# A two-layer graph attention block: logits by fp32 transposes instead of bf16 matmuls, with stages moved by one or two places

**Trace summary.** The page is one execution under the profiler, slowest core; times in us unless marked ns, Lnnn a source line. Parts: engine busy times, 40 slices in busy tenths (PEclk is TensorE's granted clock), DMA queues, the critical chain, the costliest instruction groups (busy, mean ns, idle before and its releaser), DMA issues.

```text
span 385.1 us, 9454 instructions
## 1 busy us (share of the span) xinstructions
PE 369.7 (96%) x2922; PEld 350.4 (91%) x2922; DVE 324.0 (84%) x996; ACT 344.6 (89%) x1221; POOL 327.8 (85%) x787
## 2 busy tenths in 40 slices
PE   7879999999999999999999999999999999999992
PEld 7658999999999999999999999999999999997871
DVE  5798688898889888988898889888988898887765
ACT  3379999999999999999999999999999999989961
POOL 3479989999998989899989898999899989987862
PEclk9599999999999999999999999999999999999998
DMA  7512221122233222222233222223232111111011
GB/s 264 200 57 97 70 70 69 67 87 92 75 97 96 96 70 73 82 88 78 97 97 95 73 67 84 90 76 98 95 95 72 58 54 59 54 56 56 28 42 69
DMA packets 19858, 32.21 MB, mean 84 GB/s; under 512 B 2272, under 2 KB 6880, under 8 KB 19808
## 3 DMA queue, kind: packets, MB, share of 16 engines
q1 hardware_dynamic: 19104, 30.42, 24.6%
q10 hardware_dynamic: 704, 1.18, 1.0%
HBM read 23.20 MB, written 8.39 MB: 82 GB/s over the span
## 4 chain that ended last, share of the span: by engine, by line
PE 87%; ACT 4%; DVE 4%; POOL 2%; DMA 1%; issue 0%; POOLq 0%; ACTq 0%; DVEq 0%
PE ps_xl L667 23%; PE ps_xl L637 23%; PE ps_u L688 14%; PE ps_l L663 7%; PE ps_pT L631 7%; PE ps_xl L714 4%; PE ps_z L708 3%; PE ps_z L701 3%; PE ps_l L695 2%; DMA w<-in_W_dram 1%; ACT prob L374 1%; PE ps_xl L715 1%; PE ps_small L659 1%; POOL attn L285 1%; DVE xl L488 1%; ACT lrelu L361 1%
## 5 line engine op out<-in xcount | busy, mean ns | idle before, releaser
L374 ACT ACTIVATE prob<-lrelu,negmax 128x128 f32<-128x128 f32 x256 | 99.3, 388 | 1.1 <-DVE negmax L515 1.1
L306 POOL TENSOR_TENSOR hT_lo<-hT,hT_hi 128x256 fp32r<-128x256 f32 x128 | 90.5, 729 | 5.6 <-ACT hT_hi L379 3.8
L285 POOL TENSOR_SCALAR attn<-prob,rden 128x128 f32<-128x128 f32 x256 | 90.9, 371 | 0.0
L510 DVE SCALAR_TENSOR_TENSOR hT<-expu,ps_u 128x512 f32<-128x512 f32 x64 | 44.0, 688 | 36.9 <-ACT expu L411 36.7
L688 PE MATMUL ps_u<-attn1T,xl 128*128 128x128 f32 x512 | 67.4, 275 | 0.0
L688 PEld LDWEIGHTS ps_u<-attn1T,xl 128*128 128x128 f32 x512 | 63.0, 191 | 0.3
L277 POOL TENSOR_TENSOR xT_lo<-xT_sb,xT_hi 128x256 fp32r<-128x256 f32 x64 | 52.4, 818 | 4.2 <-ACT xT_hi L366 4.1
L667 PE MATMUL ps_xl<-w_hi,hT_hi 128*128 128x258 f32 x256 | 52.6, 327 | 0.6 <-ACT lrelu L361 0.5
L637 PE MATMUL ps_xl<-w_hi,xT_lo 128*128 128x260 f32 x256 | 51.9, 325 | 0.0
L374 ACT ACTIVATION_READ_ACCUMULATOR prob<-lrelu,negmax 128x1 f32 x256 | 47.5, 186 | 0.0
L637 PE MATMUL ps_xl<-w_hi,xT_hi 128*128 128x260 f32 x256 | 42.9, 290 | 4.0 <-DVE xl L488 3.7
(11 more groups left out here) (90 smaller groups left out, 947.8 us busy)
## 6 DMA issues: line engine op xcount, KB each, us to landing
xT_sb<-in_xT_dram SPq DMA_DIRECT2D x32, 256.0 KB, 2.6
x_sb<-in_x_dram SPq DMA_DIRECT2D x32, 256.0 KB, 2.8
out_dram<-y_sb SPq DMA_DIRECT2D x32, 256.0 KB, 2.0
adj_sb<-in_adj_dram SPq DMA_DIRECT2D x32, 128.0 KB, 2.1
w1T<-in_W1T_dram SPq DMA_DIRECT2D x1, 512.0 KB, 4.1
w<-in_W_dram ACTq DMA_DIRECT2D x1, 512.0 KB, 5.7
w<-in_W_dram SPq DMA_DIRECT2D x1, 512.0 KB, 7.7
att_all<-in_att_b_dram ACTq DMA_DIRECT2D x1, 384.0 KB, 8.9
```

Source lines behind the costliest of these rows:

```text
L285: last = nc.gpsimd.tensor_scalar(attn1[:, b, h], prob1[:, b, h], rden1[:, b, h:h + 1], 1.0, ALU.mult, ALU.mult)
L306: last = nc.gpsimd.tensor_tensor(hT_lo[:, g % 2, heads], hT[:, g % 2, heads], hT_hi[:, g % 2, heads].bitcast(F32), ALU.subtract)
L374: return nc.scalar.activation(prob1[:, b, h], lrelu1[:, g % 3, h], ACT.Exp, bias=negmax1[:, b, h:h + 1], accum_out=den1[:, b, h:h + 1])
L510: nc.vector.scalar_tensor_tensor(hT[:, b], expu[:, b], 1.0, ps_u[:, :, :], ALU.min, ALU.max).then_inc(hT_done, 1)
```

**Timings so far.**

| what | value |
|---|---|
| time, median of 3 runs (lowest to highest) | 385.95 us (384.76 to 388.16) |
| the profiled execution: its own time, its span | 386.79 us, 385.1 us |
| TensorE, ScalarE, VectorE, GpSimd busy of the whole span | 96%, 89%, 84%, 85% |
| the same from 100 to 200 us of the span | 100.00, 96.46, 88.43, 90.99 us |
| granted TensorE clock from 12 to 24 us, and from 24 to 372 us | 0.69, 1.00 |
| TensorE busy from 0 to 12, 12 to 24, 24 to 36 us | 8.62, 9.86, 10.43 us |
| TensorE busy from 372 us to the end at 385.1 us | 6.08 us |
| ScalarE: row copies of lines 397 and 401, 128x128 copy of line 357, mean | 257, 237, 250 ns |
| GpSimd: split of the scores (lines 295, 297, 299), mean | 203, 202, 288 ns |
| VectorE: spread of source rows (line 544), mean from 150 to 200 us | 784 ns |

**Reference program.**

```python
def gat_layer(x, mask, W, a_src, a_dst, bias, concat):
    B, N, _ = x.shape
    H, F = a_src.shape
    xl = (x @ W).reshape(B, N, H, F)
    asrc = jnp.einsum('bnhf,hf->bnh', xl, a_src)
    adst = jnp.einsum('bnhf,hf->bnh', xl, a_dst)
    e = jax.nn.leaky_relu(asrc[:, :, None, :] + adst[:, None, :, :], NEG_SLOPE)
    e = jnp.where(mask[..., None], e, NEG_INF)
    attn = jax.nn.softmax(e, axis=1)
    out = jnp.einsum('bsdh,bshf->bdhf', attn, xl)
    if concat:
        out = out.reshape(B, N, H * F)
    else:
        out = out.mean(axis=2)
    return out + bias
mask = (adj > 0) | jnp.eye(N, dtype=bool)[None]
h = jax.nn.elu(gat_layer(x, mask, W1, att_src1, att_dst1, b1, concat=True))
h = gat_layer(h, mask, W2, att_src2, att_dst2, b2, concat=False)
return _layernorm(x + h, axis=-1, eps=1e-05)
```

**Change tried.** The mask becomes an fp32 tile (0 or -2^100). For layer 1 VectorE adds source score and mask for all four heads in one operation from PSUM, TensorE transposes the four 128x128 fp32 tiles into PSUM, and ScalarE adds the target score as the bias of the leaky ReLU, one instruction for each head. For layer 2 GpSimd adds source score and mask, and TensorE transposes that tile. The bf16 parts, the row transposes and copies, the spread of the rows and the mask and pair matmuls are gone. The high part of x is made on GpSimd instead of ScalarE, the epsilon is added on VectorE, and the power of -0.5 is taken for two graphs at once. The order inside the steps of all engines is rewritten, and stages lie fewer steps apart (the second layer's product at t-6 instead of t-8). In steps 0 to 3 TensorE gets three more matmuls of a constant tile in each.

```diff
-        FIRST, STEPS = -3, B + STORE
+        FIRST, STEPS = -2, B + STORE
 # GpSimd
-            def deviation(g): ...
-            def split_scores(g): ...
+            def high_x(g):
+                pool.wait_ge(xT_in[g // PAIR % (RING // PAIR)], 16 * (g // RING + 1))
+                nc.gpsimd.tensor_copy(xT_hi[:, g % RING], xT_sb[:, g % RING]).then_inc(x_hi_done, 1)
+            def deviations(q):
+                pair = slice(q * PAIR % RR, q * PAIR % RR + PAIR)
+                pool.wait_ge(vareps_done, q + 1)
+                nc.gpsimd.tensor_tensor(rstd[:, pair], vareps[:, pair], minus_half[:], ALU.pow).then_inc(rstd_done, 1)
+            def mask_scores2(g):
+                pool.wait_ge(xl2_done, g + 1)
+                nc.gpsimd.tensor_scalar(masked2[:, g % 2], mask[:, g % MR], xl2[:, g % 3, DO:DO + 1], 0.0,
+                                        ALU.add, ALU.add).then_inc(masked2_done, 1)
             def step(t):
+                low_x(t + 1); normalise(t - 4); deviations((t - 11) // PAIR)   # each where live, pairs in odd steps
+                high_x(t + 2); low_h(t - 6); mask_scores2(t - 7)
 # ScalarE
-            def high_x(g): ...
-            def dst_rows_out(g): ...
-            def src_rows_out(g): ...
             def leaky1(g):
+                act.wait_ge(xl_done, g + 1)
                 act.wait_ge(z1_made, g + 1)
-                nc.scalar.activation(lrelu1[:, g % 3], ps_z1[:, :, :], ACT.Prelu, alpha=NEG_SLOPE).then_inc(lrelu1_done, 1)
+                for h in range(H):
+                    target = HH * F + HH + h % HH
+                    last = nc.scalar.activation(lrelu1[:, g % 3, h], ps_z1[:, h, :], ACT.Prelu,
+                                                bias=xl[:, g % LR, h // HH, target:target + 1], alpha=NEG_SLOPE)
+                last.then_inc(lrelu1_done, 1)
             def step(t):
+                exp1_last(t - 3); expu_out(t - 5); exp2(t - 8); attn1T_out(t - 4); leaky1(t - 1)
+                high_h(t - 5); exp1_first(t - 2); prob2T_out(t - 8); leaky2(t - 7)
 # VectorE
-            def src_pairs(g): ...
-            def scores(g): ...
             def xl_out(g):
-                nc.vector.tensor_tensor(xl[:, g % LR, :, 0:HH * F], ps_xl[:, :, 0:HH * F], bias1[:], ALU.add).then_inc(xl_done, 1)
+                nc.vector.tensor_tensor(xl[:, g % LR], ps_xl[:, :, 0:GW], bias1[:], ALU.add).then_inc(xl_done, 1)
+            def variances(q):
+                pair = slice(q * PAIR % RR, q * PAIR % RR + PAIR)
+                dve.wait_ge(meanvar_done, q * PAIR + PAIR)
+                nc.vector.tensor_scalar(vareps[:, pair], meanvar[:, pair, 1], LN_EPS, None, ALU.add).then_inc(vareps_done, 1)
             def make_mask(g):
-                nc.vector.tensor_tensor(no_edge[:, g % MR], adj_sb[:, g % RING], edge_limit[:], ALU.is_le).then_inc(mask_done, 1)
+                nc.vector.scalar_tensor_tensor(mask[:, g % MR], adj_sb[:, g % RING], 0.0, mask_table[:],
+                                               ALU.is_le, ALU.mult).then_inc(mask_done, 1)
+            def mask_scores1(g):
+                source = ps_xl[:, :, HH * F:HH * F + HH].unsqueeze(3).broadcast_to([P, HG, HH, P])
+                every_head = mask[:, g % MR].unsqueeze(1).unsqueeze(1).broadcast_to([P, HG, HH, P])
+                dve.wait_ge(mask_done, g + 1)
+                dve.wait_ge(xl_made, g + 1)
+                nc.vector.tensor_tensor(masked1[:, g % 2].rearrange("p (j h) n -> p j h n", j=HG), source, every_head,
+                                        ALU.add).then_inc(masked1_done, 1)
             def step(t):
+                xl2_out(t - 7); invert2(t - 9); layer_norm(t - 12); xl_out(t - 1); max2(t - 8); invert1(t - 3)
+                residual(t - 9); elu(t - 5); max1(t - 2); moments_begin(t - 9); make_mask(t + 1)
+                moments_end(t - 9); mask_scores1(t); variances((t - 9) // PAIR)   # the last in even steps
 # TensorE
-            def rows_transpose(g): ...
-            def mask1(g): ...
-            def pairs1(g): ...
-            def pairs2(g): ...
+            def keep_busy(times):
+                for _ in range(times):
+                    nc.tensor.matmul(ps_z2[:, 0:P], ones[:], ones[:], start=True, stop=True)
+            def logits1(g):
+                after(pe, lrelu1_done, g)
+                pe.wait_ge(masked1_done, g + 1)
+                for h in range(H):
+                    last = nc.tensor.transpose(ps_z1[:, h, :], masked1[:, g % 2, h], ident[:])
+                last.then_inc(z1_made, 1)
+            def logits2(g):
+                after(pe, lrelu2_done, g)
+                pe.wait_ge(masked2_done, g + 1)
+                nc.tensor.transpose(ps_z2[:, 0:P], masked2[:, g % 2], ident[:]).then_inc(z2_made, 1)
             def product2_first(g):
-                after(pe, lrelu2_done, g)
+                after(pe, xl2_done, g)
             def step(t):
+                product2_first(t - 6); product1_first(t); product1_rest(t)
+                if 0 <= t < 4:
+                    keep_busy(3)
+                product2_rest(t - 6); prob2_transpose(t - 8); logits2(t - 7); combine1(t - 4)
+                attn1_transpose(t - 3); logits1(t); combine2(t - 8)
```

More of the change, by code:

```diff
@@ L78, in gat_block_program @@
         ident = sb("ident", [P, P])
[L79 to L87, removed]
+        masked_all = sb("masked_all", [P, P])
+        mask_table = sb("mask_table", [P, P])
+        minus_half = sb("minus_half", [P, PAIR])
         minus_one = sb("minus_one", [P, 1])
+        table_loaded = sb("table_loaded", [P, 1])
         x_sb = sb("x_sb", [P, RING, D])
@@ L93, in gat_block_program @@
         adj_sb = sb("adj_sb", [P, RING, P], I32)
-        no_edge = sb("no_edge", [P, MR, P], BF16)
-        xT_hi = sb("xT_hi", [P, XR, KC, P], F32R)
-        xT_lo = sb("xT_lo", [P, XR, KC, P], F32R)
+        mask = sb("mask", [P, MR, P])
+        xT_hi = sb("xT_hi", [P, RING, KC, P], F32R)
+        xT_lo = sb("xT_lo", [P, RING, KC, P], F32R)
         xl = sb("xl", [P, LR, HG, GW])
[L98 to L104, removed]
+        masked1 = sb("masked1", [P, 2, H, P])
+        masked2 = sb("masked2", [P, 2, P])
         lrelu1 = sb("lrelu1", [P, 3, H, P])
@@ L122, in gat_block_program @@
         prob2T = sb("prob2T", [P, 2, P])
-        resid = sb("resid", [P, 4, D])
+        resid = sb("resid", [P, RR, D])
         stats = sb("stats", [P, 2, 6])
-        meanvar = sb("meanvar", [P, 4, 2])
-        vareps = sb("vareps", [P, 2])
-        rstd = sb("rstd", [P, 4])
+        meanvar = sb("meanvar", [P, RR, 2])
+        vareps = sb("vareps", [P, RR])
+        rstd = sb("rstd", [P, RR])
         y_sb = sb("y_sb", [P, 4, D])
-        ps_small = psum("ps_small", [P, 512])
+        ps_z2 = psum("ps_z2", [P, 512])
         ps_xl = psum("ps_xl", [P, HG, 512])
@@ L246, in step @@
                     load_adj(t // PAIR + 3)
-                if t % PAIR == 0 and live(t - 6):
-                    load_x((t - 6) // PAIR)
+                if t % PAIR == 0 and live(t - 4):
+                    load_x((t - 4) // PAIR)
                 if (t - STORE) % PAIR == PAIR - 1 and live(t - STORE):
@@ L280, in normalise @@
             def normalise(g):
-                b = g % 2
                 pool.wait_ge(rden1_done, g + 1)
                 for h in range(H):
-                    last = nc.gpsimd.tensor_scalar(attn1[:, b, h], prob1[:, b, h], rden1[:, b, h:h + 1], 1.0, ALU.mult, ALU.mult)
+                    last = nc.gpsimd.tensor_scalar(attn1[:, g % 3, h], prob1[:, g % 2, h], rden1[:, g % 3, h:h + 1], 1.0, ALU.mult, ALU.mult)
                 last.then_inc(attn1_done, 1)
[L288 to L299, removed]
@@ L313, in step @@
             def step(t):
-                if live(t):
-                    split_x(t)
-                if 3 <= t < 3 + H:
+                if live(t + 1):
+                    low_x(t + 1)
+                if live(t - 4):
+                    normalise(t - 4)
+                if (t - 11) % PAIR == PAIR - 1 and live(t - 11):
+                    deviations((t - 11) // PAIR)
+                if live(t + 2):
+                    high_x(t + 2)
+                if live(t - 6):
+                    low_h(t - 6)
+                if 2 <= t < 2 + H:
                     pool.wait_ge(w2_hi_ready, 1)
-                    low_w2(slice(t - 3, t - 2), slice(0, DO))
+                    low_w2(slice(t - 2, t - 1), slice(0, DO))
                 if t == 2 + H:
@@ L321, in step @@
                     low_w2(slice(0, H), slice(DO, W2C))
[L322 to L329, removed]
+                if live(t - 7):
+                    mask_scores2(t - 7)
             nc.gpsimd.memset(ones[:], 1.0).then_inc(consts_ready, 1)
-            nc.gpsimd.memset(edge_limit[:], 0.0).then_inc(consts_ready, 1)
-            pool.wait_ge(consts_ready, 2)
+            nc.gpsimd.memset(masked_all[:], MASKED).then_inc(consts_ready, 1)
+            nc.gpsimd.memset(minus_one[:], -1.0).then_inc(consts_ready, 1)
```

(171 more changed lines are left out.)

128 lines of the change are left out of this document (32 added, 96 removed).

**Forecast.** TensorE, busy all the time from 100 to 200 us, sets the pace at 5.49 us a step. 386 us less 12 (TensorE) less 2 (start and end) plus 1 (waits): 373 us, 8 times in 10 between 366 and 381.

**Outcome.** The edit saved 3.7% of the run time.

The kernel after takes 371.23 us (371.07 to 372.55) against 385.36 us for the kernel before on the same chip: a ratio of 0.9628, with a 95% interval from 0.9573 to 0.9683. That is 14.1 us less; the spans of the two profiled executions, 385.1 and 369.1 us, are 16.0 us apart, as the profiled execution of before is one of the longer ones (386.79 us).

The account below looks back on a forecast made before the run.

Parts of the forecast that it names:

- TensorE's time in a step: TensorE, each step: 0.75 us of matmuls and row transpose go, 0.53 to 0.60 us of fp32 transposes come; saves 0.15 to 0.22 us.
- Start and end: First and last steps of the kernel: smaller stage distance and lighter setup make them 1 to 3 us shorter.
- Waits: ScalarE, about as full as TensorE at 5.3 us a step, loses part of the saving to its waits: 1 us more.
- ScalarE comes out even: ScalarE, each step: four leaky ReLUs replace one and three copies, 1.48 us for 1.47 us by durations.
- VectorE and GpSimd: Each step: VectorE trades a 0.78 us spread and two copies for about 0.67 us; GpSimd loses about 1.2, gains about 1.0.
- The strongest way to slower: Leaky ReLU waits for transposes and the preceding step's projection eviction; four-engine loop of 5.7 us a step, 398 us; slower overall 0.08.

**Why the prediction was right.**

It forecast 373 us by three terms: 12 us less for TensorE, 2 us less at the start and end, 1 us more for waits. The kernel took 371.23 us.

**The main cause is TensorE's time in a step.** The prediction said that TensorE sets the pace, that 0.75 us of logit and mask matmuls go and 0.53 to 0.60 us of fp32 transposes come, and that the difference passes into every step. The trace after shows 0.55 us for the five transposes, and the step falls from 5.505 to 5.311 us over the 51 full steps from graph 12 to graph 63: 0.194 us, within the forecast 0.15 to 0.22. That is 9.9 us seen in these steps, and 12.4 us if all 64 graphs save as much. Two runs show that this is the cause. With the bf16 mask matmul of layer 1, 0.21 us, taken from the old kernel and nothing moved, the step fell to 5.30 us and the time from 386.6 to 375.3 us. With two transposes of 0.22 us together added to the new kernel, the step rose to 5.52 us and the time to 384.2 us, 0.9946 of the kernel before on that chip. In both orders TensorE is busy for all of the 100 us between 100 and 200 us.

**Start and end: 2 us forecast, 1.7 to 3.8 us measured.** With the 12.4 us taken off, 1.7 us are left of the 14.1 us between the medians, and 3.6 us of the 16.0 us between the spans of the profiled executions (385.1 and 369.1 us). The new kernel with two transposes added was still 2.4 us faster than the old one on its chip, at a step 0.022 us longer (1.4 us over 64 graphs), which makes 3.8 us. Layer 2 put two steps later, its old distance, made the span 1.8 us longer; the first four steps without their constant matmuls made it 1.3 us longer. Both are sizes of single traces: the timed ratios of these runs, 0.9667 and 0.9678, have intervals that overlap that of the change (0.9573 to 0.9683). The split is therefore likely, not settled. What the constant matmuls do can be seen: with them the projection of graph 1 runs at the full clock from 12.4 us on (0.48 us for a group of four from start to start); without them, and after a wait of 0.85 us, it ran at the half clock (0.86 us). The Trainium skill, "TensorE: Matmul & The Clock Gate", section "What's actually happening", says that the low clock is the default and activity lifts it; the trace agrees, with a granted clock of 1.00 from 12 to 24 us with these matmuls and 0.82 without.

**Waits: 1 us forecast, none found.** The step that failed is that ScalarE comes out even, is then as full as TensorE, and loses a part of the saving to its waits. It added up durations, 1.48 us coming against 1.47 us going. But neighbours on ScalarE overlap: the four leaky ReLUs of 0.37 us each occupy 1.01 us, and ScalarE's busy time fell from 5.31 to 5.10 us a step, though the layer 1 exponentials lengthened from 388 to 416 ns each, which no run explains. TensorE was busy for 200.00 of the 200 us from 100 to 300 us, so no wait of it is left there. The Trainium skill, "ScalarE: Activation LUTs", section "What ACT_TABLE_LOAD costs", gives about 93 ns of overlap for back-to-back instructions; here it is 119 ns (four records of 374 ns in 1.14 us: (1.496 - 1.14) / 3). And even a full ScalarE cost nothing: with the cast of x put back on it, but early enough, it was busy for 100 of 100 us and the step stayed at 5.31 us, the kernel at 0.9654 of before.

**VectorE and GpSimd** stayed off the path as forecast, though both sums were wrong; it cost nothing, as TensorE stayed fuller. On GpSimd about 1.2 us were to go and 1.0 us to come. The layer 2 addition took 796 ns, though, where a multiplication of the same shape takes 369 ns, and GpSimd's busy time a step stayed at 5.0 us (90.99% of 5.505 us, 94.54% of 5.311 us). On VectorE a spread of 0.78 us and two small copies were to make way for one addition of about 0.67 us. The addition took 0.66 us, but the sum had no term for the epsilon that moved to VectorE (508 ns for two graphs) and for the longer mask instruction (340 ns, 276 ns before), and VectorE's busy time rose from 4.87 to 4.96 us a step (88.43% and 93.37%).

**The strongest way to slower**, closer stages that turn into a loop over the engines with a step of 5.7 us, did not happen, but it was near. The change casts x on GpSimd for the graph two steps ahead. With that cast on ScalarE at the same distance the kernel took 557.3 us: cast, split and normalisation then stood one behind the other between two TensorE instructions of the same step, and TensorE waited 2.2 us a step on average and worked at a granted clock of 0.90, which made the step 8.3 us. The same instruction two steps earlier gave 372.9 us.

**What to carry to other kernels.**

Where one engine is busy without a gap over whole steps, count what goes and comes on that engine from start to start and multiply by the steps; other engines count only from the point where they are fuller than it, and their busy time is less than the sum of their durations. When an instruction changes engines, look for what stands ahead of it in the new queue and what it holds up in the next one: here the place cost 184 us and the work itself nothing that could be measured. A shorter pipeline of stages saves little when the bounding engine has the same work to do at the other end: here two steps were worth 1.8 us of the span, in single traces.

**What the runs showed of the hardware that was not expected.**

On GpSimd, adding a per-partition score to a 128x128 fp32 tile took 796 ns, twice the 369 ns of multiplying such a tile by a per-partition value. Groups of GpSimd in the kernel after, 100 to 300 us (busy us, mean ns):

```profile
L263 POOL TENSOR_SCALAR attn<-prob,rden 128x128 f32<-128x128 f32 x152 | 53.7, 369 | 0.0
L268 POOL TENSOR_SCALAR masked<-mask,xl 128x128 f32<-128x128 f32 x37 | 29.5, 796 | 4.1 <-DVE xl L437 4.1
L251 POOL TENSOR_TENSOR xT_lo<-xT_sb,xT_hi 128x256 fp32r<-128x256 f32 x38 | 27.6, 727 | 0.0
L247 POOL CAST xT_hi<-xT_sb 128x256 fp32r<-128x256 f32 x38 | 15.0, 395 | 0.0
```

Line 263 multiplies twice and line 268 adds twice (the second time zero); the two also read different tiles, and why the second takes 796 ns was not tried. The cast of one input takes 395 ns for 256 columns and the subtraction of two inputs 727 ns. The Trainium skill, "GPSIMD Engine Reference", section "4.1 Engine selection", calls two-input elementwise work about twice as slow as VectorE's and one-input work about line rate; the subtraction agrees, as VectorE takes 692 ns for one of twice the columns (line 432, 128x512). Line 268, with one tile as input, does not: it takes longer than the subtraction of two inputs with twice its columns. For the cast no run shows the same instruction on VectorE.
